# Four query transposes made one, and a residual sum moved between aggregation and reciprocal

**Profile.** The page is one execution under the profiler, slowest core; times in us unless marked ns, Lnnn a source line. Parts: engine busy times, 40 slices in busy tenths (PEclk is TensorE's granted clock), DMA queues, the critical chain, the costliest instruction groups (busy, mean ns, idle before and its releaser), DMA issues. The chain is left out here.

```text
span 1708.4 us, 38175 instructions
## 1 busy us (share of the span) xinstructions
PE 1486.7 (87%) x13273; PEld 1004.1 (59%) x13273; DVE 1417.0 (83%) x2265; ACT 829.0 (49%) x1482; POOL 1171.6 (69%) x834
## 2 busy tenths in 40 slices
PE   7999999818888898888888888988888888499895
PEld 5666667415555555555555555555555555367794
DVE  4777776548999989999999999899999999488785
ACT  2454545414444444444444444444444444267688
POOL 6554540008888878888888888788888888565450
PEclk9999999959999989999999999899999999799898
DMA  3243332364466536556654665555565562342007
GB/s 130 69 105 109 88 112 80 110 145 74 105 120 114 104 94 127 102 116 122 109 98 113 120 107 113 117 93 112 110 128 103 114 122 60 104 119 63 2 2 222
DMA packets 194855, 177.52 MB, mean 104 GB/s; under 512 B 76253, under 2 KB 179799, under 8 KB 185067
## 3 DMA queue, kind: packets, MB, share of 16 engines
q1 hardware_dynamic: 186618, 171.81, 45.8%
q10 hardware_dynamic: 2928, 2.25, 0.6%
q0 software_dynamic: 5120, 1.05, 0.5%
HBM read 138.76 MB, written 48.73 MB: 110 GB/s over the span
## 5 line engine op out<-in xcount | busy, mean ns | idle before, releaser
L846 POOL TENSOR_TENSOR keep<-S,route 128x1024 f32<-128x1024 f32 x288 | 565.8, 1965 | 0.0
L843 POOL TENSOR_TENSOR decayed<-S,brep 128x512 f32<-128x512 f32 x288 | 372.8, 1295 | 181.6 <-DVE S L1007 151.2
L937 PE MATMUL ps<-delta,KV 16*128 16x128 f32 x4608 | 415.2, 296 | 78.9 <-ACT ps L867 62.2
L937 PEld LDWEIGHTS ps<-delta,KV 16*128 16x128 f32 x4608 | 312.9, 187 | 271.2 <-issue 196.9
L871 ACT ACTIVATE ps<-ps 128x512 f32<-128x512 f32 x288 | 167.6, 582 | 470.8 <-PE ps L937 470.8
L1007 DVE TENSOR_TENSOR S<-ps,keep 128x1024 f32<-128x1024 f32 x288 | 352.8, 1225 | 27.5 <-issue 1.8
L1001 DVE TENSOR_TENSOR ps<-ps,route 128x1024 f32<-128x1024 f32 x288 | 352.1, 1223 | 0.1
L867 ACT ACTIVATE ps<-decayed 128x512 f32<-128x512 f32 x288 | 173.3, 602 | 138.0 <-POOL decayed L843 101.0
L908 PE MATMUL ps<-S,held 128*32 128x128 f32 x4640 | 202.1, 292 | 37.2 <-DVE S L1007 14.5
L925 PE MATMUL ps<-zero 128*128 128x512 bf16 x576 | 225.0, 391 | 0.0
L991 DVE TENSOR_TENSOR ps<-ps,S 128x512 f32<-128x512 f32 x288 | 202.5, 703 | 23.6 <-PE ps L925 13.2
(11 more groups left out here) (180 smaller groups left out, 1687.5 us busy)
## 6 DMA issues: line engine op xcount, KB each, us to landing
brep<-beta_dram SPq DMA_DIRECT2D x280, 256.0 KB, 4.9
kvb_dram<-opb SPq DMA_DIRECT2D x144, 96.0 KB
route<-route_dram SPq DMA_DIRECT2D x72, 128.0 KB, 2.7
out_dram<-held SPq DMA_DIRECT2D x36, 256.0 KB, 3.9
parts_dram<-wtok_sb SPq DMA_DIRECT2D x18, 384.0 KB, 5.0
keyT_dram<-kT SPq DMA_DIRECT2D x18, 256.0 KB, 2.5
KV<-kvb_dram SPq DMA_DIRECT2D x288, 16.0 KB
KV<-kvb_dram SPq DMA_DIRECT2D x36, 128.0 KB
```

What stands on the lines that cost most here:

```text
L843: nc.gpsimd.tensor_tensor(decayed[:, X], S[:, at(1, X)], brep[:, (r // 2) % 2, r % 2, X * UNIT:(X + 1) * UNIT], ALU.mult).then_inc(decayed ...
L846: nc.gpsimd.tensor_tensor(grouped(keep[:, of_half(X)]), grouped(S[:, of_half(X)]), weight(r, 1, X), ALU.mult).then_inc(keep_ready, 1)
L937: mm = nc.tensor.matmul(ARG[a][X][:, u * P:(u + 1) * P], KV[32 * c:32 * c + 16, r // TG, r % TG, 2 * X + m, :], delta[32 * c:32 * c + 16, ...
```

**Old kernel.**

| what | value |
|---|---|
| median of 3 runs | 1709.97 us |
| the profiled execution, its own time | 1710.2 us |
| its span in the trace | 1708.4 us |
| TensorE matmul busy | 1486.7 us (87%) |
| VectorE busy | 1417.0 us (83%) |
| GpSimd busy | 1171.6 us (69%) |
| ScalarE busy | 829.0 us (49%) |
| granted TensorE clock, mean | 0.963 |
| first stage, 60 to 300 us: TensorE busy | 60.0 of each 60.0 us |
| turns of the attention's output, by the starts of the residual sum | 18, from 1488.2 to 1579.7 us |

**Reference program.**

```python
h = concat(patches(x) @ W.T, embed(x_txt))          # (64, 144, 256)
# attention on layernorm(h):
x_proj = silu(x @ W_in.T)
q = (xf @ W_q.T).reshape(Tt, batch, n)              # n = 32: one query for all 4 blocks
kn = k_t / (norm(k_t) + 1e-06)
retrieved = einsum('bnij,bnj->bni', S, kn)
S_upd = tanh(beta_t[..., None] * S + outer(v_t - retrieved, kn))
S_new = (1.0 - w) * S + w * S_upd
Sq = einsum('bnij,bj->bni', S_new, q_t)
out_t = einsum('bn,bnd->bd', sm, Sq * (Sq * sigmoid(Sq)))
y = cell_out @ W_out.T
h = h + y
h = h + ffn(layernorm(h))                           # 2 of 8 experts for each batch row
```

**Modification.** The queries of a group's four tiles (32 columns each) go to a tile of their own, `query`, whose 128 columns are turned by one TensorE transpose instead of four. ScalarE evicts the result without reordering it, and eight transfers with rows of 64 bytes, instead of one with 512, store it. In the attention's output, VectorE's residual sum of group g + 1 moves from the head of turn g + 1 into turn g, between the aggregation and the reciprocal.

```diff
-            opb = sb(ctx, "opb", [P, 2, NT, OPW])
+            opb = sb(ctx, "opb", [P, 2, NT, 3 * P])
+            query = sb(ctx, "query", [P, 2, NT, NS])
-            qT = sb(ctx, "qT", [NS, 2, NB, TG, SLOTS])
+            qT = sb(ctx, "qT", [P, 2, P])
...
-                sp.dma_start(qT_d[:, :, ds(n * TG + 1, TG)].rearrange("g j t s -> j g (t s)"),
-                             qT[:, u].rearrange("p g t s -> p g (t s)")).then_inc(kqT_stored[u], 16)
+                for j in range(NT):
+                    for tp in range(2):
+                        sp.dma_start(qT_d[:, :, ds(n * TG + (1 + 2 * j + tp), 1)].rearrange("g i o s -> i g (o s)"),
+                                     qT[NS * j:NS * j + NS, u, B * tp:B * tp + B].rearrange(
+                                         "p (g s) -> p g s", g=NB)).then_inc(kqT_stored[u], 16)
...
-                        nc.scalar.activation(opb[:, u, :, QO:QO + NS], P2_PS[:, :, QO:QO + NS],
+                        nc.scalar.activation(query[:, u], P2_PS[:, :, QO:QO + NS],
                                              ACT.Copy).then_inc(p2_read_act, 1)
...
-                        nc.scalar.activation(qT[:, u].rearrange("p g t s -> p t g s"),
-                                             ps[0:NS, 5, :].rearrange("p (t g s) -> p t g s", t=TG, g=NB),
-                                             ACT.Copy).then_inc(kqT_read, 1)
+                        nc.scalar.activation(qT[:, u], ps[:, 5, 0:P], ACT.Copy).then_inc(kqT_read, 1)
...
                             nc.tensor.transpose(ps[:, 4, j * P:(j + 1) * P], opb[:, u % 2, j, KO:KO + P], ident[:])
-                            mm = nc.tensor.transpose(ps[0:NS, 5, j * P:(j + 1) * P], opb[:, u % 2, j, QO:QO + NS],
-                                                     ident[:])
+                        mm = nc.tensor.transpose(ps[:, 5, 0:P], query[:, u % 2].rearrange("p j i -> p (j i)"), ident[:])
...
-                    def turn(g, u, first, last):
+                    def residual_sum(g, u):
                         hg = H[:, ds(g * NT, NT), :].rearrange("p (q k) d -> p q k d", k=2)
                         dve.wait_ge(y_ps, g + 1)
                         nc.vector.tensor_tensor(hg, hg, ps[:, 2 + 2 * u:4 + 2 * u, :].rearrange(
                             "p k (q d) -> p q k d", d=D), ALU.add).then_inc(h2_ready, 1)
+
+                    def turn(g, u, first, last):
+                        if first:
+                            residual_sum(g, u)
                         dve.wait_ge(h2_ready, g + 1)
...
                             ins = nc.vector.bn_aggr(mv[:, j, :], stats[:, j, :])
                         ins.then_inc(mv2, 1)
+                        if not last:
+                            residual_sum(g + 1, 1 - u)
                         dve.wait_ge(std2, g + 1)
                         nc.vector.reciprocal(rstd[:], std[:]).then_inc(rstd2, 1)
```

More of the change, by code:

```diff
@@ L233, in store @@
                                      opb[B * tp:B * tp + B, u, j, 0:3 * P]).then_inc(opb_stored[u], 16)
+            COLUMN_STORES = 16 * (1 + 2 * NT)
             def store_columns(sp, n, u):
@@ L283, in _ @@
                     sp.wait_ge(kt_clear, 1)
-                    sp.wait_ge(kqT_stored[0], 16 * NG + PRIMED)
+                    sp.wait_ge(kqT_stored[0], COLUMN_STORES * (NG // 2) + PRIMED)
                     load_key_columns(sp, 0, 0)
@@ L479, in group @@
                         act.wait_ge(kqT_ps, n + 1)
-                        act.wait_ge(kqT_stored[u], (n - u) * 16 + PRIMED)
+                        act.wait_ge(kqT_stored[u], (n - u) * (COLUMN_STORES // 2) + PRIMED)
                         nc.scalar.activation(kT[:, u].rearrange("p g t s -> p t g s"),
                                              ps[:, 4, :].rearrange("p (t g s) -> p t g s", t=TG, g=NB), ACT.Copy)
-                        nc.scalar.activation(qT[:, u].rearrange("p g t s -> p t g s"),
-                                             ps[0:NS, 5, :].rearrange("p (t g s) -> p t g s", t=TG, g=NB),
-                                             ACT.Copy).then_inc(kqT_read, 1)
+                        nc.scalar.activation(qT[:, u], ps[:, 5, 0:P], ACT.Copy).then_inc(kqT_read, 1)
                     act.wait_ge(kv_clear, 1)
@@ L623, in _ @@
                     store_route(sp, 0)
-                    sp.wait_ge(kqT_stored[1], 16 * NG + PRIMED)
+                    sp.wait_ge(kqT_stored[1], COLUMN_STORES * (NG // 2) + PRIMED)
                     sp.wait_ge(route_out, 16 * 12)
```

**Forecast.** The prediction took gapless TensorE to bound text embedding and a loop through the moved sum to bound the attention's output. Its terms, -3.5 + 6.0 = +2.5 us, gave 1712.5 us, range 1704.5 to 1719.

**Effect.** About level: a run takes 0.38% more time than it did.

Over 20 runs each the changed kernel took 1714.17 us (median, 1708.04 to 1720.59) and the kernel before 1707.89 us (1701.40 to 1714.25): ratio 1.0038, 95% interval 1.0027 to 1.0050. That is 6.5 us slower, within 4.6 to 8.5 us. The time lies in the forecast range and the change is on the forecast side, but past the 0.3% within which the likeliest case stood.

The account below looks back on a forecast made before the run.

Parts of the forecast that it names:

- the likeliest case: Whole kernel: time within 0.3% of the kernel before, chance 0.57; slower by over 0.3% had 0.30.
- The main cause of the loss: Attention's output: the moved sum enters a loop through transposes, product, reciprocal, shift and ScalarE's normalization; 6 us lost.
- The size of that loss: Attention's output: a period of 5.65 instead of 5.20 us, over 15 turns, fewer where transfers stretched them, 6 us lost.
- What the loop had been: Attention's output: the shift, stretched to 0.68 us beside GpSimd's product before, takes 0.16 us after the change.
- The gain in the first stage: Text embedding on TensorE: five transposes instead of eight save 0.33 us a group, 5.3 us over 16; 6.5 us altogether.
- the forecast's last 1.2 us: Last two groups of the first stage: half clock and query eviction of 0.28 instead of 0.57 us give about 1.2 us.
- The price behind the stage: SyncE's queue after the last group: seven more transfers, about 0.5 us each, start the scan 2 to 4 us later; 3 taken.
- the first half: First stage and its end: 6.5 us gained by fewer transposes, 3 us lost to the later scan start; net gain 3.5 us.
- the second: Attention's output with the sum's new place: a longer turn, 6.0 us lost in all.
- The way to the faster side: Attention's output: TensorE's product lands earlier, the sum hides behind ScalarE's evictions, kernel 1706 us; faster by over 0.3% had 0.13.

**Why the prediction was right or wrong.**

**The main cause of the loss, foreseen.** The residual sum of the next group was put between aggregation and reciprocal, and there it stands in the loop that sets a turn's length. The loop runs from the transposes of a normalized group over the next group's product, the sum, the reciprocal and the shift to ScalarE's normalization and the next transposes. Its parts measure 0.90 + 1.93 + 1.14 + 0.20 + 0.20 + 1.19 = 5.56 us, start to start, against 5.20 us a turn before. VectorE idles 1.57 us in each turn for the product. With the sum moved alone the kernel was slower by a ratio of 1.0046 (1.0024 to 1.0067) and the turns took 5.56 us. With the queries' part alone it was faster, 0.9978 (0.9959 to 0.9996). With half of TensorE's product left out of the changed kernel, the turn fell to 4.79 us, so the product's end does release it.

**The size of that loss.** The prediction had a period of 5.65 against 5.20 us and 6 us in all. Measured were 5.56 against 5.20, and 6.8 us from the first sum to the last reciprocal. The period was a little high: the shift starts 3.27 us after the product's start, where I had reckoned 3.37. The total was a little low. I had counted 15 turns and taken off something for stretched ones. From the first reciprocal to the last, all 17 distances together grew by 6.0 us (91.57 to 97.54). The first turn, from its sum to its reciprocal, grew by another 0.9 (3.67 to 4.52), which I had not counted: the second group's sum stands in it too.

**What the loop had been.** The prediction said that before the change the shift was stretched beside GpSimd's product, from 0.16 to 0.68 us, and would be short again after it. It was: 0.16 us in the steady turns of the changed kernel. So the change took 0.5 us of waiting out of each turn and put 0.9 us in: the reciprocal starts at 1544.45 though ScalarE's root was ready at 1543.56; before, it had followed the root at once.

**The gain in the first stage.** I reckoned 0.33 us a text group, TensorE having no gap there. A group went from 17.33 to 17.01 us. Three kernels with four query transposes a group ended the stage at 350.95 to 351.58 us, five with one at 343.60 to 346.86, on average 6.2 us earlier; the forecast was 6.5. The trace of the changed kernel alone shows only 4.7, and its granted clock from 300 us to the stage's end was 0.89, against 0.93 before; in the two kernels that ended the stage first it was 0.96. Part of the forecast's last 1.2 us was wrong in kind. ScalarE's smaller eviction of the queries did end earlier (345.67 us), but the stage now ends with VectorE's splitting of beta (346.57 us), which had ended level with ScalarE before.

**The price behind the stage.** I reckoned 2 to 4 us and took 3, for seven more transfers ahead of the copy of beta and the routes. From the stage's end to the first work of the scan it took 17.4 to 18.1 us in three kernels with one transfer and 20.9 to 21.2 in four with eight in that place: 3.3 us. With the eight moved behind the copy of beta it took 19.3 us: the order in the queue was about half of the price, and the rest stayed, the eight still standing ahead of the routes.

**The sum, and what stays open.** The forecast was +2.5 us and most likely within 0.3%; measured were +6.5 us (4.6 to 8.5). Both mechanisms were right, and both terms of the sum made the loss too small: -3.5 for the first half measured -6.2 + 3.3 = -2.9 us in the traces, and +6.0 for the second +6.8, together +3.9 us. The two halves timed by themselves give -3.8 (-7.0 to -0.7) and +7.9 us (4.1 to 11.5), together +4.1; intervals as wide as these are compatible with the 6.5. That the time itself, 1714.17 us, lies only 1.7 us from the forecast 1712.5 is in part luck: the forecast stood on a median of three executions, 1709.97 us, which is 2.1 us above that of twenty.

The remaining 2.6 us may come from the granted clock of the executions; the recorded clocks allow an estimate, not a proof. The 20 of the changed kernel run from 1708.04 us at a mean granted clock of 0.968 to 1720.59 at 0.956, about 1.0 us for each 0.001, and the other kernels that were timed several times do much the same (1.0 to 1.2 us). A straight line through each kernel's times, read at 0.963, gives these estimates: 1708.8 us before (29 executions), 1712.5 for the change, 1715.6 with the sum's move alone and 1705.8 with the queries alone (12 each). That is +3.7, +6.8 and -3.0 us: at equal clock the halves add up to the whole, and to the +3.9 of the traces. The changed kernel's executions had a mean clock of 0.9608, those 29 of the kernel before 0.9619 and 13 others 0.9635. The clocks of the 20 executions on which the ratio of 1.0038 rests are not on record, and whether the change itself lowers the clock is not shown. The scan, which the change does not touch, took 1101.3 to 1109.6 us in eight traces, with no order between kernels with and without the change, so single traces can't settle it either. The way to the faster side that I had named, the sum hidden behind ScalarE's evictions, needs a product that ends about 0.9 us earlier; only with half of the product left out did it happen.

**What to carry to other kernels.**

Filling an engine's wait with the next group's work pays only if that work's input is there early enough for the work to end with the wait. Follow the filler's own producer round the loop, and all inputs of what comes next: here the transposes needed both ScalarE's and VectorE's half, and the sum stood in front of one or both wherever it was put early. A saving in a stage without gaps is real, but look at who comes next in line at its end, in the DMA queue too: small transfers behind the last group belong behind what the next stage waits for. And where the executions of one kernel scatter by more than the effect, set their times against their granted clocks before explaining a remainder.

**What the runs showed of the hardware that I had not expected.**

- How long a VectorE instruction takes depends on what GpSimd does beside it. The shift on 128x4 elements took 0.16 us alone and 0.58 to 0.77 us beside GpSimd's product, ending as that ended (1548.56 and 1548.54 us). Two normalizations of 128x256 took 0.72 us alone and 2.77 us when GpSimd's products ran from 1505.95. The residual sum, which reads one operand from PSUM, took 1.20 to 1.22 us in every turn of all eight traces. The Trainium skill, page "SBUF — State Buffer", section "Who interferes with whom", says that VectorE instructions with two SBUF inputs or in a two-port mode and GpSimd's reads shut each other out for a whole instruction, and that a VectorE instruction with at most one SBUF input outside these modes doesn't. These traces agree for the shift, with two inputs from SBUF, and for the sum, with one. The normalization has one tile from SBUF, so by that rule it would have to run in a two-port mode; its mode is not in the traces.
- TensorE's first product of the scan came 12.8 to 14.3 us after the issue of the first load of the beta parts in six traces and 8.9 and 9.0 us after it in two others, of kernels whose code there is the same as in two of the six. A single trace's start of the scan may be off by 5 us for that.
- Behind the last group, eight transfers of 8 KB each took 3.85 to 3.86 us of SyncE's queue in four traces, 0.48 us each, and the single one of 64 KB that they replaced took 0.50 us; eight stores of 96 KB just before took 5.15. So the queue's time went far more by the number of transfers than by their size.
